# Two attention steps ahead of the second batch's preparation, which passes through one other PSUM bank

## What was changed

Steps 0 and 1 run up to their transposed scores and exponentials before batch 1 is spread. In attention 1 `keys_T(1)` comes after the transposed scores of step 0; in attention 2 the blocks 2 and 3 of the cross-attention are finished inside step 0, and features, keys and queries of batch 1 are computed there too. The four spreads of batch 1 no longer go through the four halves of ST, together, but through OT, one at a time: groups 0 and 1 before the loop, 2 and 3 in its iterations 2 and 3. In iterations 4 and 5 attention 1 has the context transposes, and attention 2 has the value projection in iteration 4. All spread evictions of batch 1 are ScalarE's. The loop begins at step 2 instead of step 1. GpSimd's low parts of the first expert weights move to steps 5 and 6 of attention 2, their reloads behind all key diagonals, and the count of `idle_work` changes.

```diff
+        def plain_bank(b):
+            return (own[0][0], own[0][1], own[0][2], own[0][3]) if b == 0 else (OT[:, :], OT[:, :], OT[:, SEQ:2 * SEQ], OT[:, :])
...
         def spread_bank(a, b, g):
...
-            return ST[:, g // 2, (g % 2) * T:(g % 2 + 1) * T]
+            return OT[:, :]
...
 # GpSimd
-            key_values(0)
+            max_parts(1, 0)
             query_low(1)
-            key_values(1)
-            for i in range(NG):
+            for b in range(B):
+                key_values(b)
+            max_parts(1, 1)
+            for i in range(2, NG):
                 max_parts(1, i)
...
             max_parts(2, 0)
-            weights_lo(-2, 0, second=False)
             max_parts(2, 1)
-            weights_lo(-2, 1)
             for i in range(2, NG):
                 max_parts(2, i)
+                if i == 5:
+                    weights_lo(-2, 0, second=False)
+                if i == 6:
+                    weights_lo(-2, 1)
...
 # ScalarE
             def attention(a):
+                live_queries(a, 0)
                 if a == 2:
                     features("xn", 1)
+                exponentials(a, 0, 0)
+                if a == 1:
+                    key_high(1)
+                else:
                     high_parts(1)
-                for g in (0, 2):
-                    spread_out(a, 1, g)
-                live_queries(a, 0)
-                for i in range(NG):
+                exponentials(a, 0, 1)
+                spread_out(a, 1, 0)
+                live_queries(a, 1)
+                exponentials(a, 1, 0)
+                spread_out(a, 1, 1)
+                exponentials(a, 1, 1)
+                out_rows(a, 0)
+                live_queries(a, 2)
+                for i in range(2, NG):
+                    if i < GH:
+                        spread_out(a, 1, i)
+                    elif a == 1 and i < GH + B:
+                        context(i - GH)
                     exponentials(a, i, 0)
...
-            for g in range(GH):
-                spread_out(1, 0, g)
+            spread_out(1, 0, 0)
+            spread_out(1, 0, 1)
             key_squares(1)
-            context(0)
+            spread_out(1, 0, 2)
+            spread_out(1, 0, 3)
             key_deviations(1)
             query_high(1)
-            context(1)
...
             features("xn", 0)
+            high_parts(0)
             cross_exp(2)
-            high_parts(0)
+            spread_out(2, 0, 0)
             cross_exp(3)
+            spread_out(2, 0, 2)
             cross_evac(2)
-            spread_out(2, 0, 0)
             cross_evac(3)
-            spread_out(2, 0, 2)
             attention(2)
...
 # VectorE
+                maxima(0, heads=range(2))
+                if a == 2:
+                    cross_out(2)
+                    cross_out(3)
+                maxima(0, heads=range(2, GH))
                 if a == 1:
-                    maxima(0, heads=range(2))
                     key_scale(1)
-                    maxima(0, heads=range(2, GH))
-                    maxima(1, heads=range(2))
+                else:
+                    before_plain(1)
+                maxima(1, heads=range(2))
+                if a == 1:
                     key_low(1)
-                    for g in (1, 3):
-                        spread_out(a, 1, g)
                 else:
-                    maxima(0, heads=range(2))
-                    before_plain(1)
-                    maxima(0, heads=range(2, GH))
-                    maxima(1, heads=range(2))
                     low_parts(1)
-                    plain_values(1)
-                    for g in (1, 3):
-                        spread_out(a, 1, g)
                 maxima(1, heads=range(2, GH))
...
+                    if a == 2 and i == GH + 2:
+                        plain_values(1)
...
 # TensorE
-                if a == 1:
-                    context_T(0)
-                    idle_work(8)
-                    scores(0, 2)
-                    pe.wait_ge(sem("cxT"), 1)
-                    context_T(1)
-                    scores(0, 3)
-                    idle_work(12)
-                    pe.wait_ge(sem("cxT"), 2)
-                    keys_T(1)
-                    idle_work(4)
-                else:
-                    idle_work(20, OT)
-                    plain_features(1)
-                    scores(0, 2)
-                    scores(0, 3)
-                    idle_work(3, OT)
-                    plain_keys(1)
+                if a == 2:
+                    cross_T(3)
+                    cross_values(2)
+                    cross_values(3)
+                idle_work(6)
+                scores(0, 2)
+                scores(0, 3)
+                idle_work(8)
                 scores(1, 0)
                 scores(1, 1)
+                idle_work(4)
+                max_T(0)
                 if a == 2:
-                    idle_work(4)
-                    plain_queries(1)
-                    plain_values(1)
-                max_T(0)
+                    plain_features(1)
                 for g in (2, 3):
                     pe.wait_ge(sem(spread_sem(a, 0, g)), spread_count(a, 0, g))
...
-                for g in range(GH):
-                    spread(a, 1, g)
...
+                scores_T(0, 0)
                 if a == 2:
-                    idle_work(4, OT)
+                    plain_keys(1)
+                    plain_queries(1)
+                scores_T(0, 1)
+                idle_work(4)
+                if a == 1:
+                    keys_T(1)
                 scores(1, 2)
                 scores(1, 3)
...
-                scores_T(0, 0)
-                scores_T(0, 1)
+                idle_work(4)
+                spread(a, 1, 0)
                 scores(2, 0)
                 scores(2, 1)
-                idle_work(4, OT)
+                idle_work(4)
                 max_T(1)
+                pe.wait_ge(sem(spread_sem(a, 1, 0)), spread_count(a, 1, 0))
+                spread(a, 1, 1)
+                scores_T(1, 0)
+                scores_T(1, 1)
+                idle_work(4)
                 scores(2, 2)
                 scores(2, 3)
-                idle_work(4, OT)
-                for i in range(1, NG - 2):
+                scores(3, 0)
+                scores(3, 1)
+                pe.wait_ge(sem(spread_sem(a, 1, 1)), spread_count(a, 1, 1))
+                values(0, 0)
+                values(0, 1)
+                max_T(2)
+                scores(3, 2)
+                scores(3, 3)
+                for i in range(2, NG - 2):
                     scores(i + 2, 0)
                     scores(i + 2, 1)
+                    pe.wait_ge(sem(f"ots{a}"), i - 1)
+                    if i < GH:
+                        spread(a, 1, i)
+                    elif a == 1:
+                        pe.wait_ge(sem("cx_in"), 16)
+                        context_T(i - GH)
+                    elif i == GH:
+                        plain_values(1)
                     scores_T(i, 0)
                     scores_T(i, 1)
                     max_T(i + 1)
                     scores(i + 2, 2)
                     scores(i + 2, 3)
+                    if i < GH:
+                        pe.wait_ge(sem(spread_sem(a, 1, i)), spread_count(a, 1, i))
+                    elif a == 1:
+                        pe.wait_ge(sem("cxT"), i - GH + 1)
+                    else:
+                        pe.wait_ge(sem("vp2"), B)
                     values(i - 1, 0)
                     values(i - 1, 1)
...
             plain_values(0)
-            cross_T(2)
-            cross_T(3)
             for g in range(GH):
                 if g == GH - 1:
                     pe.wait_ge(sem("vp2"), 1)
                 spread(2, 0, g)
-            cross_values(2)
-            cross_values(3)
+            cross_T(2)
             attention(2)
```

More of the change, by code:

```diff
@@ L254, in spread_sem @@
         def spread_sem(a, b, g):
-            return f"xa{a}" if (a, b) == (1, 0) or g % 2 == 0 else f"xd{a}"
+            return f"xd{a}" if (a, b) == (2, 0) and g % 2 else f"xa{a}"
         def spread_count(a, b, g):
[L260 to L264, removed]
+            if a == 1:
+                return b * GH + g + 1
+            return g // 2 + 1 if b == 0 else 2 + g + 1
         block = stack.enter_context(nc.Block())
@@ L309, in _ @@
                     key_diagonal(a, i)
[L310 to L314, removed]
+            for u in range(2):
+                sp.wait_ge(sem("wlo"), u + 1)
+                load_w1(0, 2 + u, u)
+                load_w2(0, 1 + u, u)
             sp.wait_ge(sem("combT"), 1)
@@ L518, in attention @@
                     exponentials(a, i, 1)
-                    if i > 0:
-                        out_rows(a, i - 1)
+                    out_rows(a, i - 1)
                     if a == 1 and i == NG - 2:
@@ L609, in features @@
             def features(name, b, scale=1.0):
+                bank = plain_bank(b)[0] if name == "xn" else own[b][0]
                 act.wait_ge(sem(f"{name}T"), b + 1)
```

(57 more changed lines are left out.)

## What the kernel has to compute

```python
x = x + attn(_layernorm(x), Wq, Wkv, Wo, bo, ln_g, ln_b)      # attention 1: rope, masked, 16 heads of 8
x = x + xattn(_layernorm(x), ctx_1024, ctx_1024, mask)        # one head of 128, 512 keys
x = x + ffn(_layernorm(x), Wq, bq, Wk, bk, ...)               # holds attention 2 and the experts

def ffn(x, ...):
    x = x + _layernorm(_attention(x, Wq, bq, Wk, bk, Wv, bv, Wo, bo), ln1_g, ln1_b)
    x = x + _layernorm(_moe(x, gate_w, gate_b, W1, b1, W2, b2), ln2_g, ln2_b)
    return x
# in both self-attentions, per batch and head:
scores = einsum('bqhd,bkhd->bhqk', q, k)
out = einsum('bhqk,bkhd->bqhd', softmax(scores), v)
```

## The kernel as it stood

| | |
|---|---|
| median of 3 runs | 197.16 us (197.05 to 197.17) |
| profiled execution, its own time | 197.32 us |
| its span | 195.5 us |
| PE busy | 166.0 us (85%) |
| DVE busy | 130.5 us (67%) |
| ACT busy | 111.3 us (57%) |
| POOL busy | 57.9 us (30%) |

### One profiled run, no edit

One profiled execution on the slowest core, in us unless ns is written; L12 is line 12 of the kernel. 1 busy time (PEld: TensorE's weight loads), 2 busy tenths in 40 slices (PEclk: granted clock), 3 DMA queues, 4 the chain that ended last, 5 costly groups with the idle time before them and its releaser, 6 DMA issues.

```text
span 195.5 us, 3392 instructions
## 1 busy us (share of the span) xinstructions
PE 166.0 (85%) x1164; PEld 114.5 (59%) x1164; DVE 130.5 (67%) x315; ACT 111.3 (57%) x191; POOL 57.9 (30%) x96
## 2 busy tenths in 40 slices
PE   0497889999999977788889999968998999999950
PEld 0285566556555537476555555636965777777830
DVE  0558697765562365768768785266667977877885
ACT  3733663466766525471256788912938788887700
POOL 7331220100000101101315103111007956567533
PEclk9999999999999996999999999999699999999995
DMA  5995011110000000001104230000003554432201
GB/s 181 329 281 198 8 32 30 30 34 16 0 3 0 3 0 0 0 0 27 35 15 132 66 92 0 3 0 0 3 0 120 151 160 134 136 107 57 55 2 54
DMA packets 12276, 12.20 MB, mean 62 GB/s; under 512 B 1266, under 2 KB 9052, under 8 KB 12260
## 3 DMA queue, kind: packets, MB, share of 16 engines
q1 hardware_dynamic: 10752, 10.26, 18.2%
q10 hardware_dynamic: 1508, 1.73, 2.7%
HBM read 10.34 MB, written 0.28 MB: 54 GB/s over the span
## 4 chain that ended last, share of the span: by engine, by line
PE 48%; DVE 20%; issue 9%; POOL 9%; ACT 9%; DMA 2%; POOLq 0%; DVEq 0%; ACTq 0%
PE OT L1179 7%; PE SA L1127 7%; PE ST L1159 5%; DVE mx L731 5%; POOL wlo L410 3%; PE ST L1150 2%; DMA x<-x_dram 2%; PE PM L1135 2%; PE ST L1349 2%; POOL kres L443 2%; ACT qk L502 2%; PE ST L1413 2%; ACT pt L600 2%; POOL rstd L363 1%; PE SA L1059 1%
## 5 line engine op out<-in xcount | busy, mean ns | idle before, releaser
L731 DVE TENSOR_REDUCE mx<-SA 128x2 f32<-128x512 f32 (+1 forms) x64 | 39.4, 656 | 13.9 <-PE SA L1127 12.8
L491 ACT ACTIVATE pt<-ST 128x1024 f32<-128x1024 f32 x32 | 32.7, 1026 | 10.8 <-PE ST L1159 10.8
L971 DVE TENSOR_TENSOR hlo<-ST,hhi 128x512 fp32r<-128x512 f32 x32 | 21.9, 691 | 7.0 <-ACT ST L664 5.7
L1127 PE MATMUL SA<-kz,qk 128*128 128x512 f32 (+1 forms) x56 | 22.1, 450 | 0.5
L664 ACT ACTIVATE ST<-ST,colp 128x512 f32<-128x512 f32 x32 | 20.0, 656 | 0.6 <-PE ST L1415 0.6
L376 POOL TENSOR_TENSOR mparts<-mx,zeros 128x8 fp32r<-128x8 f32 x16 | 3.4, 212 | 49.3 <-DVE mx L731 49.3
L1179 PE MATMUL OT<-pt,vp 128*32 128x256 f32 x256 | 17.1, 385 | 0.0
L408 POOL TENSOR_TENSOR wlo<-wraw,whi 128x512 fp32r<-128x512 f32 x8 | 10.3, 1291 | 21.5 <-ACT whi L561 21.5
L1413 PE MATMUL ST<-xhi,whi 128*128 128x512 f32 (+1 forms) x36 | 15.1, 419 | 1.9 <-POOL wlo L410 1.3
L663 ACT ACTIVATE hhi<-ST,colp 128x512 fp32r<-128x512 f32 x16 | 11.0, 688 | 7.1 <-PE SA L1424 7.1
L361 POOL TENSOR_SCALAR veps<-mv 128x2 f32<-128x2 f32 x10 | 2.2, 219 | 40.9 <-DVE mv L698 27.8
(11 more groups left out here) (261 smaller groups left out, 356.6 us busy)
## 6 DMA issues: line engine op xcount, KB each, us to landing
wraw<-w_dram SPq DMA_DIRECT2D x16, 256.0 KB, 3.1
qres<-scr_comb SPq DMA_DIRECT2D x8, 256.0 KB, 3.2
kz<-qk SPq DMA_DIRECT2D x56, 24.0 KB
xm<-xmask_dram SPq DMA_DIRECT2D x1, 1024.0 KB, 7.3
cst<-const_dram SPq DMA_DIRECT2D x1, 520.0 KB, 7.1
cx<-ctx_in_dram ACTq DMA_DIRECT2D x1, 512.0 KB, 9.5
rw<-rows_dram ACTq DMA_DIRECT2D x1, 460.0 KB, 8.5
cst<-const_dram ACTq DMA_DIRECT2D x1, 384.0 KB, 7.5
```

What stands on the lines that cost most here:

```text
L491: act.activation(pt[:, i % 2, 2 * p:2 * p + 2, :, :].rearrange("p j k q -> p (j k q)"), ST[:, p, :], ACT.Exp, scale=1.0 if a == 1 else flo ...
L731: dve.tensor_reduce(at[:, n, :] if i == 0 else at[:, 2 * pair:2 * pair + 2, q], SA[:, n % 2, :].rearrange("p (j k) -> p j k", j=2)[:, :, 0 ...
L971: dve.tensor_tensor(hlo[:, fb, :], hidden_bank(fb), hhi[:, fb, :].bitcast(F32), ALU.subtract).then_inc(sem("hlo"), 1)
L1127: last = mm(SA[:, n % 2, :].rearrange("p (j k) -> p j k", j=2)[:, :, 0:keys], qk[:, b, g, 0, q * P:(q + 1) * P], kz[:, i % NKZ, 2 * pair:2 ...
```

## Forecast, written ahead of the run

TensorE was taken to bound the attention loops, with TensorE, ScalarE and VectorE waiting for one another ahead of them. 197.16 less 0.15 (attention 1) plus 0.7 (attention 2), rounded down a little, gave 197.5 us, range 195.7 to 199.0.

## On the chip

Slower: a run takes 3.1% more time than it did.

The changed kernel took 206.05 us (median of 4 executions, 202.80 to 213.17) against 197.11 us before: slower, by a ratio of 1.0313 (95% interval 1.0255 to 1.0372). The ratio leaves out two executions of the four, those with the lowest clock, and so understates the medians, which are 8.9 us apart. Run again on another occasion it took 205.8 us (202.83 to 208.09) beside 197.09 before, ratio 1.0333 (1.0222 to 1.0445). The eight executions spread over 10 us, those before over 3, and their mean granted clock over the span was 0.919 to 0.971, before 0.954 to 0.986.

A forecast was written before the change was run, and what follows sets the result against it.

The forecast's parts named there:

- That TensorE bounds the loops and that insertions cost their whole length: Attention loops: TensorE busy 4.15 of 4.15 us in a steady step of attention 1, so the loops have no room.
- The price of an insertion: Loops: a spread 0.43 us, a context transpose 0.45; four insertions 1.7 in attention 1; two spreads and value projection 1.1 in attention 2.
- The lead of the earlier start in attention 1: Attention 1, scores of step 4, heads 0 and 1: issued at about 40.9 instead of 42.75, 1.9 us won.
- the forecast lead of 0.4 us: Attention 2: first score of step 4 at about 107.3 us instead of 107.72, ahead of 1.1 us of insertions.

## Afterwards

### Why the prediction was wrong

It gave 197.5 us (195.7 to 199.0), and 0.48 to slower. The side was the likeliest of the three; the size was not: 206.05.

The main cause of the measured time: single spreads, context transposes and a value projection were put into two loops in which TensorE has no room, and with them went TensorE's clock. With the spreads of groups 2 and 3 left out of both loops and the context transposes ahead of attention 1, the kernel took 198.25 us instead of 205.8, and the mean clocks of its executions were 0.954 to 0.986 instead of 0.919 to 0.971. Of those 7.6 us, work that lengthens iterations at full clock is about 4, as the two kernels also differ by about 4 us where their executions had equal clocks (198.15 to 199.15 against 202.8, at 0.970 to 0.972); the rest goes with the clock. Step by step:

1. *That TensorE bounds the loops and that insertions cost their whole length*: right. The iterations grew from 4.18 us to 4.77 and 4.94 in attention 1 and from 3.31 to 3.90 to 4.07 in attention 2; with the context transposes taken out, one was 4.18 again. The forecast still took 0.2 us off its sum because the loops might hide part of an insertion, against this step; no trace shows any part hidden.

2. *The price of an insertion* was too small: 0.43 us for a spread and 0.45 for a context transpose, 1.7 in attention 1 and 1.1 in attention 2. Measured at full clock they were 0.76 and 0.59 with all they bring, 3.1 us in attention 1 (0.4 of its first iteration is a wait for maxima) and 1.9 in attention 2, 2.2 us more than forecast. Two things were left out. The inserted matmuls write the bank OT, so they wait for the eviction that frees it: they start 0.57 us after the scores, where the masks of the transposed scores, which need no such wait, followed by 0.46. That is 0.11 us each. The larger part is that a spread alone takes 0.65 us from its start to the next matmul, and a context transpose 0.50. Before, all four spreads together took 0.70 (31.08 to 31.78): the first matmuls of the four, 0.38 us each on different rows of the array, together took 0.42, as they overlapped. One at a time the four cost 2.6. The Trainium skill, "TensorE: Matmul & The Clock Gate", Part 3 (Packing small matmuls), says that matmuls on different row groups run concurrently in the array; the trace of the kernel before agrees (0.42 us for four of 0.38).

3. *The lead of the earlier start in attention 1*, foreseen as 1.9 us at the scores of step 4, was 0.0 (42.11 against 42.13). Of these 1.9 us, 0.6 were never there: the forecast, 40.9, was set against 42.75, which is where these scores end in the trace before; they start at 42.13. Another 1.0 was missing at the first transposed scores, which start at 29.2 where 28.2 was forecast (before 33.84): ahead of them TensorE waited 0.72 us for the transfer of the keys of step 1, a wait in no term, and 0.57 us for the queries of step 0. What was given back after that was forecast within 0.3 us: 2.83 us of waiting of VectorE for the late scores of step 2, which the forecast had named, and twice 0.47 us and more of TensorE for maxima, which it had not. For attention 2 the forecast lead of 0.4 us came out larger. From the exponentials of the last step of attention 1 to the first score of step 4 the new order took 41.62 us at full clock, and the old one 42.50 at full clock, in the kernel with the new order in attention 1 alone: 0.9 us.

4. *The clock* was in no term. Every row of the loops before had 1.00, and it was taken to stay there. In one traced execution of the changed kernel, of 208.1 us, the clock was half from 44.9 to 58.5 us, and two iterations of the loop of attention 1 took 7.36 and 8.63 us, where with the same insertions at full clock they took 5.30 and 4.94: 5.8 us.

The account of that execution, whose span is 206.3 us against 195.5 before. The loop of attention 1 to its last exponentials has 8.85 us more, of which 3.1 are the insertions and the rest half clock. From there to the loop of attention 2 it has 1.82 us less (0.9 from the new order, the rest because the trace before had 3.4 us of half clock there and this one none). The loop of attention 2 has 1.94 more. Behind it, in the experts, there are 1.85 more, with half clock for 10.2 us instead of 3.4. Together 10.8 us.

With the loops and leads as measured at full clock, the forecast's sum would be an estimated 197.16 + 3.1 + 1.9 - 0.9 = 201.3 us. The two executions of the changed kernel with the highest clocks took 202.8, so 1.5 us are left that no trace puts in one place; the others, up to 213.2 us, had lower clocks. Attention 2 is the small part: changed alone it cost 1.3 us (198.39).

What stays open is what takes the clock and how long it stays low. With 21 more unread matmuls in the waits of attention 1, and 14 in those of attention 2, the kernel took 203.0 us instead of 205.8, and the clock of the traced execution was 1.00 from 30 us on through both attentions. That hints that the waits have a part in it, but four executions of 202.2 to 204.8 against eight of 202.8 to 213.2 don't show it. The same page of the Trainium skill, under "HAM oscillation — how this bites in real kernels", says that a wait of TensorE for a transfer between two bursts of matmuls can throttle it again. Here the fall at 44.9 us came after waits between 38 and 43 us, each under 1 us, in microseconds in which TensorE was 42 to 75% busy, and after 1.9 us of work without a break; no run here shows that these waits made it fall. With the loops emptied the same waits stood there and the clock fell too, for 3.4 us, and one execution of the changed kernel had a stretch of only 3.4 us in the loop of attention 1. Why the new order in attention 1 alone took 213.95 us, more than both together, at clocks of 0.867 to 0.919, is open too.

### What to carry to other kernels

Preparation moved out of a serial prologue into a loop is only hidden if the loop's bounding engine has idle time; read one full iteration first (here TensorE was busy 4.15 of 4.15 us) and price the insertion as the distance between its neighbours' starts, with the wait for the bank that it borrows. Small matmuls on different rows of the array are worth keeping side by side: here one spread alone took 0.65 us and four together 0.70. When a lead is forecast, take the time before and the time after from the same edge of the same instruction, both starts or both ends. When an order is changed so that TensorE waits more often, look at the granted clock of several executions; unread matmuls in the new waits are worth a trial, with more executions than here.

### What the runs showed of the hardware that was not expected

TensorE stayed at half clock for 13.6 us while it was busy all of that time (44.9 to 58.5 us; the window 44.5 to 58.5 has 14.00 of 14.00 busy, granted clock 0.51), after full clock during a stretch in which it was busy 21.07 of 24.50 us. With the same program the place and length of such stretches changed: within the attentions they were 21.2 to 31.4, 48.5 to 51.9 and 116.7 to 120.1 us in one trace of the changed kernel, and 44.9 to 58.5 in another, and the eight executions of this kernel differ by up to 10 us. And 35 matmuls more didn't make the kernel slower: 203.0 us in the median against 205.8, with overlapping ranges.
